# High halves of the x sums: cast by ScalarE instead of GpSimd, in a Strassen-form transformer layer on eight cores

**Profile.** One profiled execution on the slowest core, in us unless ns is written; L12 is line 12 of the kernel. 1 busy time (PEld: TensorE's weight loads), 2 busy tenths in 40 slices (PEclk: granted clock), 3 DMA queues, 4 the chain that ended last, 5 costly groups with the idle time before them and its releaser, 6 DMA issues.

```text
span 2787.7 us, 49441 instructions; the slowest of 8 cores (2769.2 to 2787.7 us)
## 1 busy us (share of the span) xinstructions
PE 2707.2 (97%) x15720; PEld 1522.5 (55%) x15720; DVE 1561.2 (56%) x2238; ACT 1158.4 (42%) x2192; POOL 964.1 (35%) x790
## 2 busy tenths in 40 slices
PE   4899999999999999999999899999999899999999
PEld 3788888886444444444444344444444445444444
DVE  7855333332556657777776766665665444444443
ACT  5654444443556554444444411111110244444442
POOL 6554333331434433333332322332220143333332
PEclk9999999999999999999999999999999999999999
DMA  5222222221243333333333365546555944443431
GB/s 167 70 76 84 92 84 92 92 88 47 69 122 114 88 122 124 136 129 136 136 125 130 142 199 162 179 152 168 157 170 161 308 163 152 139 149 135 151 133 41
DMA packets 171479, 361.04 MB, mean 130 GB/s; under 512 B 10080, under 2 KB 108400, under 8 KB 163040
## 3 DMA queue, kind: packets, MB, share of 16 engines
q1 hardware_dynamic: 164032, 333.48, 36.2%
q0 software_dynamic: 7200, 24.41, 3.5%
HBM read 217.14 MB, written 140.51 MB: 128 GB/s over the span
## 4 chain that ended last, share of the span: by engine, by line
PE 91%; DMA 3%; DVE 2%; issue 2%; ACT 1%; POOL 1%; DVEq 0%; ACTq 0%; SPq 0%; POOLq 0%
PE pb L449 10%; PE pb L453 10%; PE pb L451 10%; PE pb L531 7%; PE pb L534 7%; PE pb L437 7%; PE pb L533 7%; PE pb L439 7%; PE pb L440 7%; PE pb L615 4%; PE pb L614 4%; PE pb L616 4%; DMA k_rg<-rg_d 1%; PE pb L602 1%; PE pb L583 1%
## 5 line engine op out<-in xcount | busy, mean ns | idle before, releaser
L449 PE MATMUL pb<-a_xc,a_w1c 128*128 128x512 bf16 x1344 | 510.6, 380 | 7.9 <-ACT a_b L1032 4.0
L451 PE MATMUL pb<-a_xc,a_w1c 128*128 128x512 bf16 x1344 | 510.4, 380 | 0.0
L453 PE MATMUL pb<-a_xc,a_w1c 128*128 128x512 bf16 x1344 | 510.4, 380 | 0.0
L941 DVE TENSOR_TENSOR f_acc<-pb,f_acc 128x512 f32<-128x512 f32 x416 | 284.3, 690 | 206.2 <-PE pb L534 206.0
L531 PE MATMUL pb<-b_w2c,b_h 128*128 128x512 bf16 x896 | 341.0, 381 | 6.7 <-DVE f_acc L939 3.6
L534 PE MATMUL pb<-b_w2c,b_h 128*128 128x512 bf16 x896 | 340.9, 380 | 0.0
L533 PE MATMUL pb<-b_w2c,b_h 128*128 128x512 bf16 x896 | 340.7, 380 | 0.0
L437 PE MATMUL pb<-a_w1c,a_xc 128*128 128x256 bf16 x896 | 247.6, 276 | 24.6 <-DVE a_w1c L700 16.9
L437 PE MATMUL pb<-a_wvg,a_xc 128*128 128x256 bf16 x896 | 244.4, 273 | 5.8 <-ACT v_b L1032 5.8
L439 PE MATMUL pb<-a_w1c,a_xc 128*128 128x256 bf16 x896 | 247.8, 277 | 0.0
L440 PE MATMUL pb<-a_w1c,a_xc 128*128 128x256 bf16 x896 | 247.7, 276 | 0.0
(11 more groups left out here) (203 smaller groups left out, 4920.6 us busy)
## 6 DMA issues: line engine op xcount, KB each, us to landing
b_h<-h_d SPq DMA_DIRECT2D x64, 896.0 KB, 6.3
h_d<-a_h SPq DMA_DIRECT2D x32, 1280.0 KB, 4.8
k_rb<-rb_d SPq DMA_DIRECT2D x64, 640.0 KB, 4.0
rg_d<-v_gs SPq DMA_DIRECT2D x64, 256.0 KB, 2.2
rb_d<-v_st SPq DMA_DIRECT2D x64, 256.0 KB, 2.4
a_w1f<-w_l SPq DMA_DIRECT2D x16, 1024.0 KB, 7.0
h_d<-a_h SPq DMA_DIRECT2D x32, 512.0 KB, 5.0
b_w2f<-w_l SPq DMA_DIRECT2D x16, 1024.0 KB, 9.5
```

The costliest lines, as they stand in the source:

```text
L449: te.matmul(out, W[:, i - 1, 0, ks], X[:, :, i - 1, 0, k, :], start=(fresh and k == 0), stop=False, skip_group_check=True)
L451: te.matmul(out, W[:, i - 1, 0, ks], X[:, :, i - 1, 1, k, :], start=False, stop=False, skip_group_check=True)
L453: last = te.matmul(out, W[:, i - 1, 1, ks], X[:, :, i - 1, 0, k, :], start=False, stop=(k == 3), skip_group_check=True)
```

**Timings so far.**

- time, median of 3: 2792.96 us (2788.53 to 2793.85)
- profiled execution, time: 2789.29 us
- profiled execution, span of the slowest core: 2787.7 us
- spans of the eight cores: 2769.2 to 2787.7 us
- granted TensorE clock, by core: 0.990 to 0.996
- TensorE busy: 2707.2 us (97%)
- VectorE busy: 1561.2 us (56%)
- ScalarE busy: 1158.4 us (42%)
- GpSimd busy: 964.1 us (35%)

**Reference program.**

```python
xn = _layernorm(x)                       # x: (8, 2048, 1024)
# attention, 4 heads, head sizes 256 (q, k) and 512 (v, g)
q, k, v = xn @ Wq * dk ** -0.5, xn @ Wk, xn @ Wv
gk = log_sigmoid(xn @ Wgk1 @ Wgk2 + bgk2) / 16.0
S = S * exp(g_t)[:, None] + k_t[:, None] * v_t[None, :]; o_t = q_t @ S      # scan over the rows
o = o * rsqrt(mean(o * o) + EPS) * g_norm_weight
g = xn @ Wg; o = o * (g * sigmoid(g)); attn = o @ Wo
# network, width 4096
ffn = relu(xn @ w1 + b1) @ w2 + b2
out = x + attn + ffn
```

**Change tried.** The bfloat16 high halves of the sums T5, T7, T6 (three casts per tile of x, 128 x 512) and of T4 (one cast) are made by ScalarE, in two new functions, in place of GpSimd. GpSimd keeps the sum T4 and the low halves of T6 and T4; its first wait is now for all three sums of VectorE. In the quads that prepare a tile, the three casts stand in ScalarE's stream before `v_post(q)` and the cast of T4 behind it.

```diff
--- before.py
+++ after.py
@@ -1076,6 +1076,16 @@
                 sc.wait_ge(s_ev, 4 * cp + z + 1)
                 act(flat(X[:, jj, i, 0]), lnf[cp][z][:], AF.Copy).then_inc(s_bh, 1)
 
+        def x_sum_high(cp):
+            X, jj = XC[cp // JC], cp % JC
+            for z, (i, src) in enumerate(((5, lnf[cp][0]), (7, lnf[cp][2]), (6, lnf[cp][3]))):
+                sc.wait_ge(s_T, 3 * cp + z + 1)
+                act(flat(X[:, jj, i - 1, 0]), src[:], AF.Copy).then_inc(s_Th, 1)
+
+        def x_last_high(cp):
+            sc.wait_ge(s_T4, cp + 1)
+            act(flat(XC[cp // JC][:, cp % JC, 3, 0]), lnf[cp][1][:], AF.Copy).then_inc(s_Th, 1)
+
         def w1_hi(s, of):
             A = w1_parts(s)
             sc.wait_ge(raw_sem(s), raw_no(s))
@@ -1299,7 +1309,10 @@
         x_high(0, (0,))
         first_high((1,))
         x_high(0, (1, 2))
-        first_high((2, 6, 5, 7, 4, 3))
+        first_high((2,))
+        x_sum_high(0)
+        first_high((6, 5, 7, 4, 3))
+        x_last_high(0)
         sc.wait_ge(s_cin, 48)
         c1(0)
         inverse(1)
@@ -1307,6 +1320,7 @@
         cu2(0)
         x_blocks(1)
         x_high(1)
+        x_sum_high(1)
         inverse(2)
         for q in range(NQ):
             kd, nk = kind(q), kind(q + 1)
@@ -1328,6 +1342,7 @@
                     hi11(q + 1)
             if q == 0:
                 norm(2)
+                x_last_high(1)
             if q - 1 in cp_at and cp_at[q - 1] < 7:
                 norm(cp_at[q - 1] + 1, (0, 1) if q == 1 else (0,))
             if q in cp_at:
@@ -1347,8 +1362,11 @@
                 x_high(cp_at[q])
                 if cp_at[q] < 7:
                     inverse(cp_at[q] + 1)
+                x_sum_high(cp_at[q])
             if kd == "V":
                 v_post(q)
+            if q in cp_at:
+                x_last_high(cp_at[q])
             if nk == "K":
                 gate_exps(q + 1)
             if kd == "K":
@@ -1433,16 +1451,11 @@
             p, jj = cp // JC, cp % JC
             f11, f21, f12, f22 = lnf[cp]
             X = XC[p]
-            for z, (i, src) in enumerate(((5, f11), (7, f12), (6, f22))):
-                gp.wait_ge(s_T, 3 * cp + z + 1)
-                gp.tensor_copy(flat(X[:, jj, i - 1, 0]), src[:]).then_inc(s_Th, 1)
-
+            gp.wait_ge(s_T, 3 * cp + 3)
             gp.tensor_tensor(out=f21[:], in0=f21[:], in1=f22[:], op=ALU.add).then_inc(s_T4, 1)
             gp.wait_ge(s_Th, 4 * cp + 3)
             gp.tensor_tensor(out=flat(X[:, jj, 5, 1]), in0=f22[:], in1=flat(X[:, jj, 5, 0]),
                              op=ALU.subtract).then_inc(s_Tlp, 1)
-            gp.wait_ge(s_T4, cp + 1)
-            gp.tensor_copy(flat(X[:, jj, 3, 0]), f21[:]).then_inc(s_Th, 1)
             gp.wait_ge(s_Th, 4 * cp + 4)
             gp.tensor_tensor(out=flat(X[:, jj, 3, 1]), in0=f21[:], in1=flat(X[:, jj, 3, 0]),
                              op=ALU.subtract).then_inc(s_Tlp, 1)
```

**After the run.** Change in run time: +0.96%.

The change made the kernel slower: the ratio to the kernel before is 1.0096 (95% interval 1.0065 to 1.0127), about 27 us on 2790 us (18 to 35); the changed kernel took 2819.11 to 2821.30 us. The profiled executions agree: the slowest core's span went from 2787.7 to 2817.6 us.

The account below looks back on a forecast made before the run. TensorE was taken to bound the kernel nearly everywhere, without slack in the first 200 us's V quads. To 2793 us came 15.6 us of stalls in tiles 4 to 7 and 5 us in earlier tiles: 2814 us, range 2803 to 2828.

Parts of the forecast that it names:

- The casts' cost is not the point, their place is: ScalarE's order in x preparation: casts of about 0.55 us each matter because three stand ahead of the V gate and next evictions.
- TensorE wants cu3 3.9 us before it comes, in tiles 4 to 7: V quads: cu3 ends at about 140.1, wanted at 136.2; a new 3.9 us stall in each of four tiles, 15.6 us.
- Tiles 0 to 3 cost 5 us together: Early x tiles: serial gate moves normalised rows by about 1.6 us each in tiles 1 to 3; tile 0 some 0.5.
- The clock: TensorE behind the new pauses: a lower granted clock could make it more than 2814 us; no size given.
- The sum: Whole kernel: 15.6 us of stalls in tiles 4 to 7 plus 5 us before them, 2793 + 20.6 = 2814 us.
- The strongest case on the other side: Start bound by VectorE, faster beside an idle GpSimd, with room for late evictions: about 2785 us; chance of faster 0.05.

**Why the forecast of a slower kernel was right, and which term it left out.**

The cause. ScalarE takes its instructions in order. The new casts wait for VectorE's sums, and they were put ahead of three gate activations and of cu3, the eviction that TensorE needs for its next product. TensorE was the limit there and had no slack. It now pauses 4.4 us behind each of five x tiles, and in the steady stretch, from tile 4 on, the matmuls behind each pause run at half clock and take 1.7 to 2.5 us more. The number that shows it: adding to the kernel before only the wait for VectorE's sums, at the same place and with no cast moved, gave a ratio to it of 1.0103 (1.0087 to 1.0119), against 1.0096 (1.0065 to 1.0127) for the whole change. Putting the same casts on ScalarE behind cu3 gave 0.9999 (0.9987 to 1.0011).

Point by point:

- "The casts' cost is not the point, their place is": shown by these two runs. ScalarE is busy 42% of the span, and 32 more casts of 0.62 us fit into time in which it waited anyway. PSUM — Partial Sum Buffer, a page of the Trainium skill, says under "Engine vs sequencer instructions" that the queues of ScalarE, VectorE and GpSimd are strict FIFO; the traces agree, as the gate, which in the kernel before followed directly on the small activations of the next normalisation, started at 121.15 us, 4.8 us after their end (116.34), behind the waiting casts.
- "TensorE wants cu3 3.9 us before it comes, in tiles 4 to 7": the mechanism was right. The pause measured 4.43 to 4.44 us, the same on all eight cores in total (22.2 us in five). The forecast stopped at the end of cu3 and left out the 0.36 us from there to the first matmul (123.99 to 124.35).
- "Tiles 0 to 3 cost 5 us together" (0.5 us for tile 0 and 1.6 each for tiles 1 to 3, where ScalarE's normalisation would come later; the terms add to 5.3): 4.4 us by the block evictions of tile 4 (104.94 us before, 109.38 after), of which 0.5 us is the later arrival of x. The sum came close with another split, which is luck. TensorE's transposes were 1.6 us late at tile 2 (59.54 to 61.18 us) and 4.1 us late at tile 3 (76.75 to 80.81 us), so tile 3 itself added only 0.4. It has the same 4.44 us pause on cu3 as the later tiles, but there the kernel before had a wait of 2.55 us for ScalarE, at 98.65 us, and a half-clock stretch of its own.
- The clock was the term left out of the sum: it was named only as a way to more than 2814 us. It is 1.7, 2.4, 2.4 and 2.5 us in the four steady tiles, 9.0 us together. Filling the pauses with useless matmuls, with ScalarE as late as in the changed kernel, made the stretch from the block evictions of tile 4 to the first weights behind tile 7 shorter by 8.9 us (125.2 to 116.3 us), and the ratio was 1.0071 (1.0053 to 1.0089). TensorE: Matmul & The Clock Gate, a page of the Trainium skill, says under "HAM oscillation — how this bites in real kernels" that a wait which comes back in each turn of a loop makes each turn start at the low clock; by that rule five such pauses cost five slow starts, and the trace of the changed kernel agrees: the granted clock was 0.50 behind all five pauses (as from 150.8 to 155.8 us) and 1.00 behind each such stretch. It is no rule without exception: with the gate put ahead of the casts, one pause of 3.69 us left the clock at 1.00.
- The sum: four pauses of 3.9 and 5 us before them gave 20.6 us and a forecast of 2814. Measured were about 27 us, and 2820. The four steady tiles lost 25.5 us together (99.7 us before, 125.2 after). In that are 17.7 us of pause and 9.0 of half clock, less 1.8 us, by which the kernel before was itself longer there than the one with the casts behind cu3 (97.9 us, no pause at all). That makes 24.9 of the 25.5. With the 4.4 before them it is the delay of 30.0 us seen at the first weights behind tile 7. Another 2.5 us appear before the first K quad (the first quad for q and k). There both kernels have a wait of 2.9 us for ScalarE (213.60 us before, 243.57 after), but only in the changed one does the clock fall behind it (0.51 from 244.5 to 248.0 us, against 1.00), and a later wait is 1.92 us long in place of 0.42. Of those 32.5 us, 29.2 are left at the first state of the scan (2196.1 to 2225.3 us); where the 3 us between go stays open.
- The strongest case on the other side, VectorE faster beside an idle GpSimd and the evictions not late: its first half is real. L680 took 0.69 us in place of 1.11, and with the casts behind cu3 two quads take 20.24 us in place of 20.7 to 20.9. SBUF — State Buffer, a page of the Trainium skill, says under "Who interferes with whom" that a VectorE instruction with two SBUF inputs contends with a GpSimd instruction that reads SBUF; the trace agrees, as L680 is such an instruction, and took 1.11 us where a GpSimd cast ran beside it and 0.69 where none did. The second half is what failed: the evictions are late. And even with them on time the relief is not the 8 us of that case. On core 0 the first K quad comes 3.3 us earlier (717.0 to 713.7 us), but 1.5 us of that is the earlier arrival of x, and by the medians of the eight cores it is 0.3 us (716.2 and 715.9), within their spread. The time of the whole kernel can't be told from the time before.

**What to carry to other kernels.**

When work moves to an engine that is idle half the time, ask which wait it brings along and what stands behind it in that engine's order: here the wait cost 1%, and the work nothing. Put a dependent instruction behind the evictions that the limiting engine asks for, at the place where the engine already waits for the same producer. On TensorE price a new pause above its length: the steady tiles here paid 1.7 to 2.5 us of half clock on top of each 4.4 us.

**What the runs showed of the hardware that was not expected.**

- A filled pause keeps the clock up, though what made the pause is still there: 36 matmuls whose result nobody reads, in the place of 4.1 of 4.4 us of pause, kept the granted clock at 1.00 in the preparation of tiles 4 to 7 and made a kernel with more work faster by 8.9 us over these four tiles.
- The slow stretch varied behind equal pauses. In the changed kernel it was 17 matmuls after a pause of 4.44 us, starting 0.65 us late, and 24 at once after one of 4.43 us. With the gate ahead of the casts and the evictions behind them, the clock stayed at 1.00 behind a pause of 3.69 us (at 95.60 us) and was 0.52 from 146.0 to 151.8 us behind one of 3.68. Behind a wait of 2.87 us it stayed at 1.00 in the kernel before, and was 0.50 (209.8 to 213.1 us) behind one of 2.85 with the casts behind cu3.
- A releaser can be misread: where GpSimd's low half ended last before the product that waits for cu3 (120.07 us), the trace named it, while the start (120.31 us) was 0.35 us after the end of ScalarE's eviction, as it was by 0.36 and 0.37 us in the kernels where the trace names ScalarE.
